# Masked attention over 16 pairs of heads: the mask written into the score banks by ScalarE, with a new order of steps

**Profile.** How to read it: one execution, slowest core, us unless ns; L and a number is a source line. 1 busy time by engine, 2 the same in 40 slices (tenths; PEclk the granted TensorE clock), 3 DMA queues, 4 the chain that set the end, 5 groups by cost and what they waited for, 6 DMA issues and landing times.

```text
span 196.4 us, 3162 instructions; the slowest of 8 cores (192.6 to 196.4 us)
## 1 busy us (share of the span) xinstructions
PE 182.6 (93%) x1128; PEld 160.3 (82%) x1128; DVE 144.2 (73%) x287; ACT 93.4 (48%) x215; POOL 94.3 (48%) x54
## 2 busy tenths in 40 slices
PE   7893999999989999998999899999999899998992
PEld 7792789988978888987898799979998889876771
DVE  2675539856959596999598969995968597767825
ACT  2335235827354636463636462665266423465710
POOL 2525728694544573457337634744474440413400
PEclk9997599999999999999999999999999999999998
DMA  5898199953343334331532073222110302000002
GB/s 139 269 241 341 31 295 298 346 169 110 108 160 110 107 107 160 110 107 52 217 107 107 9 252 92 70 81 95 42 68 0 107 23 88 0 0 5 0 0 107
DMA packets 7664, 23.22 MB, mean 118 GB/s; under 512 B 864, under 2 KB 1248, under 8 KB 7648
## 3 DMA queue, kind: packets, MB, share of 16 engines
q1 hardware_dynamic: 7648, 23.01, 35.8%
HBM read 22.49 MB, written 0.52 MB: 117 GB/s over the span
## 4 chain that ended last, share of the span: by engine, by line
DVE 52%; PE 20%; ACT 14%; DMA 6%; issue 5%; SPq 1%; DVEq 0%; ACTq 0%
ACT s_ps L627 10%; DVE rot_q L750 9%; DVE probs L801 7%; DMA raw_v<-w_v 6%; PE y_ps L396 6%; DVE pT_lo L807 5%; DVE q_ps L743 5%; DVE q_full L758 5%; PE y_ps L516 5%; DVE attn_lo L811 4%; DVE minus_max L787 4%; PE q_ps L347 4%; ACT attn_hi L641 3%; DVE rot_k L765 3%; DVE minus_max L789 2%
## 5 line engine op out<-in xcount | busy, mean ns | idle before, releaser
L269 POOL TENSOR_TENSOR wo_lo<-raw_o,wo_hi 128x1024 fp32r<-128x1024 f32 x16 | 38.2, 2388 | 50.0 <-ACT wo_hi L584 50.0
L269 POOL TENSOR_TENSOR wq_lo<-raw_q,wq_hi 128x1024 fp32r<-128x1024 f32 x15 | 36.1, 2404 | 30.9 <-ACT wq_hi L584 30.9
L627 ACT ACTIVATE s_ps<-s_ps,minus_max 128x128 f32<-128x128 f32 x64 | 25.3, 397 | 33.8 <-DVE minus_max L789 33.8
L347 PE MATMUL q_ps<-xT_hi,wq_hi 128*128 128x256 f32 x128 | 32.0, 285 | 3.1 <-DVE q_full L758 2.7
L347 PE MATMUL q_ps<-xT_lo,wq_hi 128*128 128x256 f32 x128 | 31.0, 278 | 0.0
L635 ACT ACTIVATE pT_hi<-s_ps 128x768 fp32r<-128x768 f32 x16 | 13.0, 813 | 33.7 <-PE s_ps L472 33.6
L347 PEld LDWEIGHTS q_ps<-xT_hi,wq_hi 128*128 128x128 f32 x128 | 24.1, 189 | 4.2 <-ACT wq_hi L584 3.9
L750 DVE TENSOR_TENSOR rot_q<-q_ps,tab 64x512 f32<-64x512 f32 x32 | 22.0, 688 | 6.9 <-PE q_ps L347 6.3
L516 PE MATMUL y_ps<-wo_hi,attn_hi 128*128 128x512 f32 x64 | 25.7, 401 | 0.3 <-DVE attn_lo L811 0.3
L516 PE MATMUL y_ps<-wo_hi,attn_lo 128*128 128x512 f32 x64 | 25.3, 396 | 0.0
L516 PE MATMUL y_ps<-wo_lo,attn_hi 128*128 128x512 f32 x64 | 25.3, 396 | 0.0
(11 more groups left out here) (124 smaller groups left out, 374.1 us busy)
## 6 DMA issues: line engine op xcount, KB each, us to landing
raw_q<-w_q SPq DMA_DIRECT2D x16, 512.0 KB, 3.6
raw_o<-w_o SPq DMA_DIRECT2D x16, 512.0 KB, 4.1
raw_k<-w_k SPq DMA_DIRECT2D x8, 256.0 KB, 4.2
raw_v<-w_v SPq DMA_DIRECT2D x4, 512.0 KB, 10.1
x_sb<-x SPq DMA_DIRECT2D x2, 256.0 KB, 3.3
tab<-tables SPq DMA_DIRECT2D x1, 320.0 KB, 9.4
tab<-tables SPq DMA_DIRECT2D x1, 256.0 KB, 7.1
bt<-b_t SPq DMA_DIRECT2D x2, 128.0 KB, 9.1
```

What stands on the lines that cost most here:

```text
L269: nc.gpsimd.tensor_tensor(dst, src, hi.bitcast(F32), ALU.subtract).then_inc(done, 1)
L347: yield i, lambda: nc.tensor.matmul(dst, parts[w][:, c, :], xs[:, c, :], start=(i == 0), stop=(i == len(passes) - 1))
L627: a = nc.scalar.activation(s, s, ACT.Exp, bias=minus_max[:, rows, h:h + 1], accum_out=row_sum[:, rows, h:h + 1])
```

**Starting point.**

- measured time, median of 3: 197.17 us
- the profiled execution's own time: 198.15 us
- span of the profiled core (slowest of 8): 196.4 us
- TensorE busy: 182.6 us (93%)
- VectorE busy: 144.2 us (73%)
- ScalarE busy: 93.4 us (48%)
- GpSimd busy: 94.3 us (48%)
- chain that ended last: VectorE 52%, TensorE 20%, ScalarE 14%, DMA 6%, issue 5%

**Task.**

```python
x = hidden_states                        # (8, 256, 512)
xn = _layernorm(x)
# attention: 32 query heads, 8 key/value heads, head size 128
q, k, v = heads(xn @ wq.T), heads(xn @ wk.T), heads(xn @ wv.T)
q = q * cos + _rotate_half(q) * sin
k = k * cos + _rotate_half(k) * sin
k, v = repeat(k, 4), repeat(v, 4)
scores = einsum('bhqd,bhkd->bhqk', q, k) / sqrt(128)
scores = scores * scale                  # 0.5, 1.5 or 1 by key, for query rows from 107 on
scores = scores + causal                 # 0 or the lowest float32
attn = einsum('bhqk,bhkd->bhqd', softmax(scores), v)
s = merge(attn) @ wo.T
# four low-rank experts (rank 16), the top two by router logit
gates = softmax(top2(xn @ router_w.T))
delta = sum_e gates_e * (B_e @ (A_e @ xn)) * 4
out = x + s * silu(delta)
```

**Change tried.** From the third pair on, the mask matmul of each head is gone: ScalarE copies a float32 table `seed` (zeros, and the causal mask twice) over both score banks as soon as the probabilities of the pair before in those banks have been read, and the score matmuls add to it. The transposes of the probabilities start only at a bank's first column block. With it come: in a step, queries are projected in one piece ahead of the probabilities times values; ScalarE does both heads' exponents and then the attention's high part and the weights' high parts; VectorE rotates the next queries ahead of the attention's low part. At the start, the second pair's queries go into a score bank ahead of the value projection, the value projection goes by halves of the weights, the second half of the value weights has a buffer of its own (shared with `xn` and the output tile), the second value low part and the experts' and B's splits move from VectorE to ScalarE and GpSimd, and two loads swap places. The router's choice of two experts is written in fewer, larger VectorE operations, in steps 4 to 7.

```diff
@@ -100,7 +100,8 @@
         ident = sb("ident", [P, P])
         tab = sb("tab", [P, T_COLS])
         x_sb = sb("x_sb", [P, TILES, DM])
-        xn = sb("xn", [P, TILES, DM])
+        spare = sb("spare", [P, 2 * TILES, DM])
+        xn, y = spare[:, 0:TILES, :], spare[:, TILES:, :]
...
         gm = sb("gm", [P, TILES, 2, ER], F32R)
         gm_T = sb("gm_T", [2 * ER, SEQ], F32R)
         silu = sb("silu", [P, TILES, DM])
-        y = sb("y", [P, TILES, DM])
 
 
...
@@ -233,18 +238,17 @@
                     sp.dma_start(raw_k[:, u % RING, :], w_k[u]).then_inc(k_in[u % RING], 16)
                 else:
                     if u >= 1:
-                        sp.wait_ge(wv_hi_done, 2)
-                        sp.wait_ge(wv_lo_done, 2)
+                        sp.wait_ge(xT_done, TILES)
                     for h in range(2):
                         cols = slice(UNIT * h, UNIT * (h + 1))
-                        sp.dma_start(raw_v[:, cols], w_v[u, :, cols]).then_inc(v_in[h], 16)
+                        sp.dma_start(raw_v[u][:, cols], w_v[u, :, cols]).then_inc(v_in[2 * u + h], 16)
 
             for t in range(TILES):
                 sp.dma_start(x_sb[:, t, :], x[P * t:P * (t + 1), :]).then_inc(x_in[t], 16)
             load("k", 0)
             load("q", 0)
+            load("q", 1)
             sp.dma_start(tab[:, 0:T_COSQ], tables[:, 0:T_COSQ]).then_inc(k_table_in, 16)
-            load("q", 1)
             sp.dma_start(tab[:, T_COSQ:], tables[:, T_COSQ:]).then_inc(tables_in, 16)
             load("v", 0)
             for what, u in (("k", 1), ("q", 2)):
...
@@ -311,6 +319,14 @@
             for m in range(2):
                 nc.gpsimd.affine_select(mask[:, m, :], zeros[:, :], [[-1, P]], ALU.is_ge, MASKED, base=0,
                                         channel_multiplier=1).then_inc(mask_done, 1)
+            nc.gpsimd.affine_select(lower[:, :, :, :].rearrange("p t e f -> p (t e f)"), ones[:, 0:TILES * EXPERTS * EXPERTS],
+                                    [[0, TILES], [1, EXPERTS], [-1, EXPERTS]], ALU.is_gt, 0.0, base=0,
+                                    channel_multiplier=0).then_inc(lower_done, 1)
+            pool.wait_ge(lower_done, 1)
+            nc.gpsimd.memset(seed[:, 0:P], 0.0).then_inc(seed_done, 1)
+            for m in range(2):
+                nc.gpsimd.affine_select(seed[:, P * (m + 1):P * (m + 2)], zeros[:, :], [[-1, P]], ALU.is_ge, MASKED, base=0,
+                                        channel_multiplier=1).then_inc(seed_done, 1)
             pool.wait_ge(half_done, 1)
             for t in range(TILES):
 
...
@@ -320,9 +336,11 @@
             pool.wait_ge(wq_lo_done, 1)
             low_part("q", 1)
             low_values(0, 0)
-            pool.wait_ge(wv_lo_done, 2)
+            low_values(0, 1)
             low_part("k", 1)
             low_part("q", 2)
+            pool.wait_ge(arhi_done, 1)
+            low(ar_parts[1][:, :, :], ar[:, :, :], ar_parts[0][:, :, :], ar_done)
             low_part(*step_parts(0)[0])
             low_values(1, 0)
             low_values(1, 1)
...
@@ -370,9 +390,10 @@
             def project_q(p, h):
                 if h == 0:
                     pe.wait_ge(wq_hi_done, p + 1)
-                    if p >= 1:
+                    if p >= 2:
                         pe.wait_ge(q_ready, p)
-                for i, matmul in project(q_ps[:, SEQ * h:SEQ * (h + 1)], [w[:, p % RING, h] for w in wq]):
+                bank = s_ps[1][:, h, 0:SEQ] if p == 1 else q_ps[:, SEQ * h:SEQ * (h + 1)]
+                for i, matmul in project(bank, [w[:, p % RING, h] for w in wq]):
                     if h == 0 and i == 2 * DC:
                         pe.wait_ge(wq_lo_done, p + 1)
                     mm = matmul()
...
@@ -398,6 +419,16 @@
                         if w == 1:
                             mm.then_inc(v_proj, 1)
 
+            def project_first_v():
+
+                for half in range(2):
+                    pe.wait_ge(wv_hi_done, half + 1)
+                    for xs in (xT_hi, xT_lo):
+                        for tile in range(TILES):
+                            for c in range(DC // 2 * half, DC // 2 * (half + 1)):
+                                nc.tensor.matmul(y_ps[tile][:, :], xs[:, c, P * tile:P * (tile + 1)], wv[0][:, c, :],
+                                                 start=(half == 0 and xs is xT_hi and c == 0), stop=False)
+
             def experts_mid():
 
...
@@ -454,10 +485,13 @@
                 if t == 0:
                     pe.wait_ge(mask_done, 2)
                     pe.wait_ge(identb_done, 1)
+                if t >= 2:
+                    pe.wait_ge(seeded, t - 1)
                 for h in range(2):
                     bank = s_ps[t % 2][:, h, :]
-                    nc.tensor.matmul(bank[:, P:ROWS], ident_b[:, :], mask[:, :, :].rearrange("p m k -> p (m k)"),
-                                     start=True, stop=False, skip_group_check=True)
+                    if t < 2:
+                        nc.tensor.matmul(bank[:, P:ROWS], ident_b[:, :], mask[:, :, :].rearrange("p m k -> p (m k)"),
+                                         start=True, stop=False, skip_group_check=True)
                     nc.tensor.matmul(bank[:, LATE], q_full[:, r, h, P:SEQ], k_full[:, kr, :], start=False, stop=False,
                                      skip_group_check=True)
...
@@ -469,7 +503,8 @@
                 for h in range(2):
                     p = probs[:, t % 2, h, :]
                     for c in range(0, ROWS, P):
-                        mm = nc.tensor.transpose(s_ps[t % 2][:, h, c:c + P], p[:, c:c + P], ident[:, :])
+                        mm = nc.tensor.matmul(s_ps[t % 2][:, h, c:c + P], p[:, c:c + P], ident[:, :], start=(c == 0),
+                                              stop=True, is_transpose=True, skip_group_check=True)
                 mm.then_inc(pT_done, 1)
...
@@ -535,9 +570,9 @@
             project_first_k()
             project_q(0, 0)
             project_q(0, 1)
-            project_v(0, range(TILES), FIRST)
             project_q(1, 0)
             project_q(1, 1)
+            project_first_v()
             project_v(0, range(TILES), LAST)
             scores(0)
             side_work(0)
@@ -550,8 +585,8 @@
                 if t == 1:
                     project_v(1, [0], FIRST + LAST)
                 project_q(t + LEAD, 0)
+                project_q(t + LEAD, 1)
                 prob_value(t - 1)
-                project_q(t + LEAD, 1)
                 if t == 1:
                     project_v(1, [1], FIRST + LAST)
...
@@ -633,6 +668,13 @@
                 if t >= 1:
                     act.wait_ge(pv_done, t)
                 nc.scalar.activation(pT_hi[:, :, :], s_ps[t % 2][:, :, 0:ROWS], ACT.Copy).then_inc(pThi_done, 1)
+
+            def seed_scores(t):
+                if t == 2:
+                    act.wait_ge(seed_done, 3)
+                act.wait_ge(pT_ready, t - 1)
+                nc.scalar.activation(s_ps[t % 2][:, :, 0:ROWS], seed[:, :].unsqueeze(1).to_broadcast([P, 2, ROWS]), ACT.Copy)\
+                    .then_inc(seeded, 1)
 
             def attn_high(t):
...
@@ -666,36 +708,41 @@
             act.wait_ge(wk_hi_done, 1)
             high_part("k", 1)
             high_part("q", 2)
+            act.wait_ge(experts_in, 16)
+            high(ar_parts[0][:, :, :], ar[:, :, :], arhi_done)
             high_part(*step_parts(0)[0])
             values_high(0, 0)
             values_high(0, 1)
-            values_part(1, 0)
             exponents(0, 0)
             exponents(0, 1)
             mid_out()
+            values_part(1, 0)
             values_part(1, 1)
             high_part(*step_parts(0)[1])
             for t in range(1, STEPS):
                 parts = step_parts(t)
                 probs_high(t - 1)
-                for what, u in parts[:-1]:
-                    high_part(what, u)
+                seed_scores(t + 1)
                 exponents(t, 0)
+                exponents(t, 1)
                 attn_high(t - 1)
-                exponents(t, 1)
                 if t == 1:
                     values_high(1, 0)
-                for what, u in parts[-1:]:
+                for what, u in parts:
                     high_part(what, u)
                 if t == 1:
                     values_high(1, 1)
                 side_out(t)
+                if t == ROUTE:
+                    act.wait_ge(b_in, 32)
+                    high(bt_hi[:, :], bt[:, :], bthi_done)
                 if t == ROUTE + 1:
                     act.wait_ge(gate_shift, 1)
                     nc.scalar.activation(gate[:, :, :], gate[:, :, :], ACT.Exp).then_inc(gate_exp, 1)
 
             a, b = PAIRS - 2, PAIRS - 1
             probs_high(a - 1)
+            seed_scores(b)
             exponents(a, 0)
             high_part("o", a)
             exponents(a, 1)
...
@@ -737,14 +784,19 @@
             def both_heads(column):
                 return tab[:, column:column + SEQ].unsqueeze(1).to_broadcast([P, 2, SEQ])
```

(91 more changed lines are left out.)

**Outcome.** New time over old: 1.052, so slower.

The changed kernel took 208.14 us (median of 9 runs, 206.58 to 213.98); the kernel before took 197.45 us beside it (median of 10). The ratio is 1.052, 95% interval 1.048 to 1.055; it leaves out the runs, that of 213.98 us among them, in which the cores of one die showed a lower clock than the others. The prediction had said 198.0 us, range 191.5 to 202.5, slower with a chance of 0.53: the direction was right, the size was not.

A forecast was written before the change was run, and what follows sets the result against it. The prediction took VectorE's serial order as the limit in the steady steps: 197.2 us before, +6.5 for middle and end, -5.5 for the start, about 198; expected 198.0 us, range 191.5 to 202.5.

The forecast's parts named there:

- plain pair of steps: Two steady steps with one key projection: 1.75 us VectorE idle less 1.0 gained, +0.8 us, five times, +4.
- Both terms of that sum: Per pair of steps: VectorE idle about 1.75 us for the key projection, less 1.0 us from ScalarE's earlier exponents.
- The start: Before the steps: second query projection fills TensorE's 3.22 us idle, values follow at speed, second value half loads earlier; about -5.5 us.
- expert turns: TensorE's transposes for the experts in steps 3 and 9, said to wait as the key projections do; +2 us.
- should be hidden: ScalarE's mask writes into the score banks run beside VectorE's row maxima, so no cost was counted.
- The last stage: The end of the kernel, behind step 13; the forecast gave "the last steps" -1 us.
- steps 1 and 2: Step 2's first wait of VectorE for the key projection, +1.5 us.
- The rival: TensorE limits the steps: missing masks (3 us) and fewer query waits (1.5) count, late subtraction absorbed; 189 us; faster 0.40.

**Why the prediction was right in direction and 10 us short.**

**The main cause, as predicted in kind.** The forecast said that the attention's low part, moved behind the rotation of the next queries on VectorE, would make the key projection wait and leave VectorE idle behind it. That one line is the cause of the slowdown: with it alone put back the changed kernel took 195.28 us, 2.1% under the 199.5 us of the kernel before beside it, where the changed kernel is 5.2% over; on the cores that kept their clock it is 187.5 us against 196.4. Put alone into the kernel before, the line made 225.22 us of 199.5. In the trace, six key projections waited 11.6 us for it where it had been 0.5.

**The size of a plain pair of steps: right.** Forecast was +0.8 us for each two steps with one key projection. The pairs 5 and 6, 7 and 8, 11 and 12 came out at +1.0, +0.7 and +1.4, and with the clock held up by matmuls of zeros in TensorE's waits at +0.8, +0.7 and +0.8. Both terms of that sum came out too. The forecast had VectorE idle 1.75 us for the keys, and in step 6 it was 1.79. The forecast took 0.5 us per step off VectorE's wait for the exponents, and where VectorE has no other work in that wait it went from 2.27 to 1.78 us, in the kernel before and then in the changed one:

```profile
148.05 0.18 DVE L795 RECIPROCAL row_inv<-row_sum 128x4 f32<-128x4 f32 x1 [2.27 <-ACT s_ps L627]
```

```profile
153.84 0.18 DVE L847 RECIPROCAL row_inv<-row_sum 128x4 f32<-128x4 f32 x1 [1.78 <-ACT s_ps L662]
```

**The start: right in kind, near in size.** Forecast was -5.5 us, and between the slowest cores of the two profiles it was -5.1. TensorE no longer idles for the first value weights, and in that profile the first pass of the value projection runs at the full clock. A part of the agreement is the choice of core: the core read before is the one with the latest start (36.6 us, where the eight cores have 32.8 to 36.6), and by the medians of the eight cores the start gained 3.9 us. In a second profile of the changed kernel the clock was 0.81 to 0.83 from 17 to 34 us on all eight cores, and step 1 began at 31.2 to 32.6 us instead of 29.7 to 31.5.

**Failed step: the expert turns were mis-sized.** "The expert turns in steps 3 and 9, which wait the same way, +2" priced them as two short waits beside the plain pairs. The pairs 3 and 4, 9 and 10 took +3.9 and +3.8 us: together 7.7 where forecast was 2 plus two times 0.8. With the clock held up by matmuls of zeros in the waits they took +2.5 and +2.9, together 5.4: so about 1.8 us of the miss are the turns themselves and 2.3 the clock. A turn is more than a short wait of TensorE (1.4 and 1.3 us). It holds up the transposes of the probabilities behind it, and through them ScalarE's high part and VectorE's low part, so that VectorE idled 1.6 us in step 3 and 2.0 us in step 9. Added to the 0.8 of a plain pair that makes 2.4 and 2.8, close to the +2.5 and +2.9 measured.

**Failed step: the clock was left out of the steps.** All waits were priced at full speed. After waits of 1.7 to 2.7 us the granted clock fell to 0.50 (1.2 GHz) behind four of the six key projections on the slowest core, and the next step's transposes took 1.48 us instead of 0.82. With seven matmuls of zeros in the waits the clock never fell to 0.50 in the steps and the kernel took 205.47 us, against 208.76 for the changed kernel on the same chip: 3.3 us. In the first profile of the changed kernel, core 6, whose clock fell only once, took 145.2 us for steps 1 to 13 with the same waits, against 149.0 on the slowest core. The Trainium skill, page "TensorE: Matmul & The Clock Gate", section "Part 1: The HAM clock gate (the "warmup" mystery)", says that this gate lets through either all of the clock or half of it; the levels 1.00 and 0.50 here agree.

**Failed step: the writes of the mask "should be hidden".** In the steps they are: in step 3 the write ran from 60.30 to 61.12 us, while the row maxima ended at 61.52 and the exponents began at 61.56. But the last write stands, behind a wait of 1.02 us for VectorE, ahead of the exponents of the last pair but one, on the chain that ends the kernel. The last stage grew by 1.2 us where -1 was forecast; with the mask matmul back for that pair alone it was 24.1 us instead of 25.8. With all mask matmuls back the kernel took 204.71 us against 199.5 before, ratio 1.026 in place of 1.052. The last stage makes up 1.9 us of that. The rest is not the writes themselves: at full clock the pairs of steps 3 to 12 take the same with and without them to within 0.1 us. It goes with the clock, which with the mask matmuls fell to 0.50 between 60 and 190 us on none of the eight cores. That these matmuls kept the clock up is read from that trace and was not isolated.

**What is left over.** For steps 1 and 2 the forecast was +1.5 us and the traces have +2.7: VectorE idled 2.51 us for the keys of step 2, where 1.75 was reckoned with. Step 13 took 0.4 us more on the slowest core, and 0.5 us less (10.0 against 10.5) on the cores whose clock had not fallen just before.

**The rival.** The forecast's way to the other side was that TensorE is the limit in the steps, 189 us. (Its own terms, 197.2 less 5.5, 3 and 1.5, add up to 187.2.) TensorE was relieved of 28 matmuls, and the span grew all the same; VectorE's serial order was the limit with the late subtraction. With that line put back the rival would have been near: 187 us on the die that kept its clock, since then TensorE waits for almost nothing. Whether that gain comes from the missing masks or from ScalarE's new order was not taken apart.

The sum, then: -5.1 for the start, +2.7 for steps 1 and 2 (forecast 1.5), +10.9 for steps 3 to 12 (forecast 6), +0.4 for step 13 and +1.2 at the end (forecast -1) make +10.1 us in the traces, where +1 was forecast.

**What to carry to other kernels.**

When two operations on an in-order engine swap places, ask of each who waits for it on another engine, and whether the first engine then waits for that one in turn: here 2.8 us of rotation ahead of a 0.7 us subtraction closed a loop between VectorE and TensorE, and TensorE's spare time could not absorb it. Price waits of TensorE with the clock that follows them, and not only by their length; the cores of one execution that kept their clock give the price without it. An operation that is hidden in the steady steps has to be looked at again in the last stage, where the chain is another.

**What the runs showed of the hardware that was not expected.**

Waits as short as 1.74 us were followed by the half clock and others of 1.74 and 1.66 us were not: on the slowest core of the changed kernel it came behind the waits of 2.69 (step 2), 1.74 (step 4), 1.87 (step 8) and 1.85 us (step 12), but not behind 1.74 us (step 6) and 1.66 us (step 10). On core 6 of the same execution, waits of 1.74, 1.93, 1.88, 1.68 and 1.86 us from step 4 on were followed by none. In the second profile of the same kernel it came in other places and lengths. So one core's profile gives only a sample of this cost.

A third level showed too, 0.81. With the subtraction put back ahead of the rotation on VectorE, TensorE was busy all the time in the steps, and core 0 had long stretches at it, here in two means and in one such stretch:

```profile
60.00:100.00 40.00, 39.94 (x249) 36.49 (x249) 33.84 (x72) 25.32 (x58) 22.64 (x11) 0.91 0.41 121
100.00:140.00 40.00, 40.00 (x244) 36.67 (x243) 29.83 (x56) 23.66 (x55) 21.33 (x10) 0.88 0.33 100
100.00:110.00 10.00, 10.00 (x59) 9.11 (x58) 7.28 (x14) 6.49 (x17) 5.87 (x3) 0.81 0.32 108
```

while core 5, on the other die, kept 1.00 from 60 to 140 us at the same work. The two dies differ by 4.8 us (192.2 against 187.4 us, medians of four cores). The Trainium skill, page "TensorE: Matmul & The Clock Gate", section "Part 1: The HAM clock gate (the "warmup" mystery)", tells of a current limiter that holds a whole die at 13/16 of the clock under dense matmuls, which is 0.8125. The level agrees. That it takes a die as a whole and stays while the load lasts does not agree with the runs here. With the subtraction put back, the level came and went within the steps; in two of the six executions cores 2 and 3 kept a mean of 0.97 while cores 0 and 1 had 0.92. With seven matmuls of zeros in the waits, between 40 and 180 us cores 4 and 5 were at 0.81 for some 7 us, cores 6 and 7 at another time for some 8 us, and cores 0 to 3 never. So part of what a better order gains can be taken back by the clock, and which cores it is taken from changes from run to run.
